# Rows of the first expert blocks picked on chip while the scatters run, and other work moved between engines

## What was changed

The expert stage gets a new way to the rows of its first three blocks. VectorE turns row numbers into one key per token and block, compares it with the numbers 0 to 255 and writes a 0/1 tile of 128 x 256 for each of the 16 token tiles; TensorE multiplies each token tile with it and sums the 16 in PSUM (`pick`, 32 products per block). The later blocks still come from DRAM, and only their loads wait for the scatters. In both attentions ScalarE and VectorE split all eight weight units. In the second attention GpSimd weighs and adds the gathered rows of batches 1 to 3, and VectorE keeps batch 0 and the statistics. The diff without its declarations:

```diff
@@ -621,11 +620,7 @@
                 pe.wait_ge({"Q": q_ready, "K": k_ready, "V": v_ready, "Z": z_ready}[kind], n + 1)
 
         def wait_unit(eng, kind, half):
-            i = units.index((kind, half))
-            if i < EARLY:
-                eng.wait_ge(unit_dve, i + 1)
-            else:
-                eng.wait_ge(unit_pool, i - EARLY + 1)
+            eng.wait_ge(unit_dve, units.index((kind, half)) + 1)
 
         def unit_halves(i):
             kind, half = units[i]
@@ -707,25 +702,6 @@
 
             @block.gpsimd
             def _(pool):
-                one, scale = (m.consts[:, i:i + 1] for i in range(2))
-
-                def split_unit(i):
-
-                    pool.wait_ge(unit_loaded[i], 16 * (1 if units[i][0] == O else KD))
-                    raw = staged(i)
-                    done = sum(3 if units[e][0] == Q else 2 for e in range(EARLY, i)) - (i - EARLY)
-                    if units[i][0] == Q:
-                        pool.tensor_tensor(raw, raw, scale.to_broadcast([P, KD * SIDE]), ALU.mult).then_inc(unit_step, 1)
-                        pool.wait_ge(unit_step, done + 1)
-                        done += 1
-                    hi, lo = unit_halves(i)
-                    raw = unit_raw(i)
-                    over = one.to_broadcast([P, KD * SIDE]) if units[i][0] == O else \
-                        one.rearrange("p (k n) -> p k n", k=1).to_broadcast([P, KD, SIDE])
-                    pool.tensor_tensor(hi, raw, over, ALU.mult).then_inc(unit_step, 1)
-                    pool.wait_ge(unit_step, done + 1)
-                    pool.tensor_tensor(lo, raw, as_f32(hi), ALU.subtract).then_inc(unit_pool, 1)
-
                 def norm_of(n, i):
 
                     j = place[i]
@@ -753,16 +729,23 @@
                     pool.wait_ge(x_mixed, TPB * (b - 1) + t + 1)
                     back.gather(pool, m, b, t)
 
+                def mix_of(b, t):
+
+                    tile = TPB * b + t
+                    row = m.x[:, tile, :]
+                    n = 2 * (tile - TPB)
+                    back.wait(pool, b, t)
+                    pool.tensor_tensor(back.rows[:, :, t, :], back.rows[:, :, t, :],
+                                       m.weight[:, :, tile:tile + 1].to_broadcast([P, 2, D]), ALU.mult).then_inc(x_weighted, 1)
+                    pool.wait_ge(x_weighted, n // 2 + 1)
+                    pool.tensor_tensor(row, row, back.rows[:, 0, t, :], ALU.add).then_inc(x_half, 1)
+                    pool.wait_ge(x_half, tile + 1)
+                    pool.tensor_tensor(row, row, back.rows[:, 1, t, :], ALU.add).then_inc(x_mixed, 1)
+
                 if first:
                     make_constants(pool, m, const_step, const_ready)
                     pool.wait_ge(const_ready, 1)
-                if first:
-                    root_of(0)
-                    split_unit(3)
-                else:
-                    split_unit(3)
-                    root_of(0)
-                split_unit(4)
+                root_of(0)
                 if returning:
                     gather(1, 0)
                     gather(1, 1)
@@ -772,8 +755,6 @@
                         root_of(b + 1)
                     for i in pool_norms:
                         norm_of(n, i)
-                    if n < 3:
-                        split_unit(n + 5)
                     if biased and n == 0:
                         add_bo(0)
                     if returning:
@@ -781,6 +762,15 @@
                             gather(b + 1, p + 2)
                         elif b + 2 < B and p >= NP - 2:
                             gather(b + 2, p - NP + 2)
+                        if b == 0:
+                            for t in mixed_at(1, p + 1):
+                                mix_of(1, t)
+                        elif p == NP - 1 and b + 2 < B:
+                            mix_of(b + 2, 0)
+                        elif p + 1 < TPB and b + 1 < B:
+                            mix_of(b + 1, p + 1)
+                        if b == 0 and p == NP - 1:
+                            mix_of(2, 0)
                     if biased and p == UT_AT[1] + 1 and b + 1 < B:
                         add_bo(b + 1)
 
@@ -831,7 +821,7 @@
 
                     ge(act, t_done, NTURN * (n - 1) + t_of[i][-1] + 1)
                     if n == 0 and i == 0:
-                        act.wait_ge(unit_pool, 2)
+                        act.wait_ge(unit_dve, 5)
                     for h in range(2):
                         act.activation(prob_tile(j, h), s_ps[i % 2][:, h, 0:width[j]], ACT.Exp, bias=negmax[:, j, h:h + 1],
                                        accum_out=sums[:, j, h:h + 1], scale=-1.0).then_inc(exp_ready, 1)
@@ -865,7 +855,8 @@
                 unit_hi_of(1)
                 if returning:
                     k_of(0)
-                    unit_hi_of(2)
+                    for i in range(2, 5):
+                        unit_hi_of(i)
                     ut_of(0, 0)
                     ut_of(0, 1)
                 else:
@@ -879,6 +870,9 @@
                 if returning:
                     for unit in range(TPB):
                         v_of(unit)
+                else:
+                    unit_hi_of(3)
+                    unit_hi_of(4)
                 for n in range(N):
                     b, p = divmod(n, NP)
                     if n >= 1:
@@ -901,6 +895,8 @@
                     exp_of(n, 3)
                     for q in t_of[0] + t_of[1]:
                         turn_of(n, q)
+                    if n < 3:
+                        unit_hi_of(n + 5)
                 for q in t_of[2] + t_of[3]:
                     turn_of(N - 1, q)
                 z_of(N - 1)
@@ -1033,6 +1029,12 @@
                                              ALU.mult, ALU.add).then_inc(x_mixed, 1)
                     dve.wait_ge(x_mixed, tile + 1)
                     chain.inc(dve.bn_stats(m.bn[:, tile, :], row))
+
+                def stats_of(b, t):
+
+                    tile = TPB * b + t
+                    dve.wait_ge(x_mixed, tile + 1)
+                    chain.inc(dve.bn_stats(m.bn[:, tile, :], m.x[:, tile, :]))
 
                 def aggregate(b):
 
@@ -1075,7 +1077,11 @@
                 if not returning:
                     k_of(0)
                     unit_lo_of(2)
-                q_of(0)
+                    q_of(0)
+                unit_lo_of(3)
+                unit_lo_of(4)
+                if returning:
+                    q_of(0)
                 for n in range(N):
                     b, p = divmod(n, NP)
                     more = n + 1 < N
@@ -1108,13 +1114,15 @@
                         norm_of(n, TPB - 1)
                     for q in t_of[0] + t_of[1]:
                         turn_of(n, q)
+                    if n < 3:
+                        unit_lo_of(n + 5)
                     if p == AFTER_AT and b >= 1:
                         after_batch(b - 1)
                     if b + 1 < B:
                         if returning:
                             if p < TPB:
                                 for t in mixed_at(b + 1, p):
-                                    mix_of(b + 1, t)
+                                    stats_of(b + 1, t)
                                 if p == TPB - 1:
                                     aggregate(b + 1)
                             elif p in (UT_AT[0] - 1, UT_AT[1] - 1):
@@ -1499,8 +1512,8 @@
             def _(sp):
                 def load_rows(j):
 
-                    if j >= 2:
-                        sp.wait_ge(turned, j - 1)
+                    if j >= PICKED + 2:
+                        sp.wait_ge(turned, j - PICKED - 1)
                     sp.dma_start(rows[:, j % 2, :, :],
                                  g.sent[BLOCK * j:BLOCK * j + BLOCK, :].rearrange("(i p) d -> p i d", p=P)) \
                         .then_inc(rows_loaded[j % 2], 16)
@@ -1511,9 +1524,6 @@
                     sp.dma_start(g.made[BLOCK * j:BLOCK * j + BLOCK, :].rearrange("(i p) d -> p i d", p=P),
                                  y_sb[:, j % 2, :, :]).then_inc(y_stored[j % 2], 16)
 
-                sp.wait_ge(scattered, 16 * 2 * NT)
-                load_rows(0)
-                load_rows(1)
                 for j in range(NBLOCK):
                     if 2 <= j + 2 < E:
                         if j >= 2:
@@ -1523,7 +1533,9 @@
                         g.load_w1(sp, j + 2)
                         sp.wait_ge(o_done, NF * (j + 1))
                         g.load_w2(sp, j + 2)
-                    if j + 2 < NBLOCK:
+                    if j + 2 == PICKED:
+                        sp.wait_ge(scattered, 16 * 2 * NT)
+                    if PICKED <= j + 2 < NBLOCK:
                         load_rows(j + 2)
                     if j >= 1:
                         store(j - 1)
@@ -1546,6 +1558,8 @@
                     pool.wait_ge(o_done, NF * (j - 1))
                     pool.indirect_dma_start(g.w2[:, par, :], None, g.w2_dram, index).then_inc(g.w2_fetched[par], 16)
 
```

(66 more changed lines are left out.)

## The computation

```python
x = x + attention0(layernorm(x), ctx)            # 16 heads of 64, causal, biases
# experts: the two best of 8 per token, 2048 tokens
logits = layernorm(x) @ Wg                       # 2048 x 8
top_vals, top_idx = top_k(logits, 2)
comb = softmax(top_vals) * alpha[top_idx]
for e in range(8):                               # only chosen tokens count
    hdn = layernorm(x, ln_w[e], ln_b[e])
    a = gelu_tanh(hdn @ fc1_w[e] + fc1_b[e])     # 256 -> 1024
    out += comb[:, e] * (a @ fc2_w[e] + fc2_b[e])  # 1024 -> 256
x = x + out
x = x + attention1(layernorm(x), ctx)            # 16 heads of 64, keys within 128 of the query
x = x + adapters(layernorm(x))
```

## Baseline

| what | value |
|---|---|
| time, median of 3 runs (lowest to highest) | 1531.79 us (1530.34 to 1534.7) |
| the profiled execution: time, span | 1530.32 us, 1528.6 us |
| mean granted TensorE clock | 0.924 |
| busy share: PE, DVE, ACT, POOL | 85%, 66%, 53%, 31% |
| `ex_y` products (L1674) in 23 blocks x 8 steps x 2 | 736 instructions, 190.8 us busy |
| `ex_h` products (L1661) | 1104 instructions |
| scatters (L1551) | 32 instructions on POOL, 32.3 us busy |

### One profiled run, no edit

The page is one execution under the profiler, slowest core; times in us unless marked ns, Lnnn a source line. Parts: engine busy times, 40 slices in busy tenths (PEclk is TensorE's granted clock), DMA queues, the critical chain, the costliest instruction groups (busy, mean ns, idle before and its releaser), DMA issues. The chain is left out here.

```text
span 1528.6 us, 25646 instructions
## 1 busy us (share of the span) xinstructions
PE 1292.5 (85%) x8910; PEld 1059.4 (69%) x8910; DVE 1010.9 (66%) x2687; ACT 808.0 (53%) x1922; POOL 476.2 (31%) x578
## 2 busy tenths in 40 slices
PE   4999999999996039889999917889999999996786
PEld 3777777777776038889999905677777777874564
DVE  5787888777775314445555445777788788785565
ACT  3566666666652115546666514456555556653663
POOL 3733223332221430012222144424224322223474
PEclk9999999999996559999999958899999999998897
DMA  8420000000003134645666321100000000000001
GB/s 168 133 98 1 4 12 1 2 2 2 1 1 118 56 100 159 228 171 209 217 218 217 108 89 49 35 1 19 12 1 22 9 1 1 2 1 11 8 26 51
DMA packets 58870, 97.96 MB, mean 64 GB/s; under 512 B 25316, under 2 KB 48376, under 8 KB 52760
## 3 DMA queue, kind: packets, MB, share of 16 engines
q1 hardware_dynamic: 46136, 52.69, 11.0%
q0 software_dynamic: 8816, 42.96, 8.0%
q10 hardware_dynamic: 3792, 0.67, 0.3%
HBM read 83.99 MB, written 19.45 MB: 68 GB/s over the span
## 5 line engine op out<-in xcount | busy, mean ns | idle before, releaser
L734 POOL TENSOR_TENSOR att_probs<-att_probs,att_rsum 128x384 f32<-128x384 f32 x320 | 216.7, 698 | 587.1 <-DVE att_rsum L988 586.5
L836 ACT ACTIVATE att_probs<-att_s,att_negmax 128x256 f32<-128x256 f32 (+3 forms) x512 | 264.4, 526 | 179.7 <-DVE att_negmax L983 179.7
L1227 PE MATMUL att_ring<-ident,att_probs 128*128 128x128 f32 x1280 | 177.9, 281 | 21.8 <-DVE att_z_lo L965 9.9
L1674 PE MATMUL ex_y<-g_w,ex_a 128*128 128x256 f32 x736 | 190.8, 382 | 0.0
L1227 PEld LDWEIGHTS att_ring<-ident,att_probs 128*128 128x128 f32 x1280 | 137.6, 141 | 65.4 <-issue 36.3
L1576 ACT ACTIVATE ex_a<-ex_h,g_small 128x256 f32<-128x256 f32 x184 | 87.1, 473 | 180.6 <-PE ex_h L1661 178.6
L1612 DVE TENSOR_TENSOR ex_w_lo<-g_w,ex_w_hi 128x512 fp32r<-128x512 f32 x92 | 101.9, 1109 | 102.3 <-ACT ex_w_hi L1568 98.8
L1244 PE MATMUL att_ring<-att_pT,att_v 128*64 128x256 f32 (+1 forms) x1536 | 156.4, 354 | 0.0
L848 ACT ACTIVATE att_pT<-att_ring 128x512 f32<-128x512 f32 (+1 forms) x192 | 98.1, 554 | 82.7 <-PE att_ring L1227 82.7
L1661 PE MATMUL ex_h<-ex_t_hi,ex_w_hi 128*128 128x256 f32 x368 | 137.4, 373 | 2.3 <-DVE ex_t_lo L1606 2.3
L1674 PEld LDWEIGHTS ex_y<-g_w,ex_a 128*128 128x128 f32 x736 | 128.2, 192 | 10.3
(11 more groups left out here) (300 smaller groups left out, 3017.6 us busy)
## 6 DMA issues: line engine op xcount, KB each, us to landing
g_w<-in_L_ffn_fc_w SPq DMA_DIRECT2D x16, 1024.0 KB, 7.3
ex_rows<-sent_rows SPq DMA_DIRECT2D x23, 256.0 KB, 5.8
made_rows<-ex_y SPq DMA_DIRECT2D x23, 256.0 KB, 2.4
x_sb<-in_x SPq DMA_DIRECT2D x4, 512.0 KB, 5.9
out<-x_sb SPq DMA_DIRECT2D x4, 512.0 KB, 2.9
sent_rows<-in_x SPq DMA_DIRECT2D x1, 1792.0 KB, 24.4
c_rows<-in_ctx SPq DMA_DIRECT2D x3, 512.0 KB, 5.3
g_small<-small_rows SPq DMA_DIRECT2D x8, 134.0 KB, 5.8
```

What stands on the lines that cost most here:

```text
L734: pool.tensor_tensor(prob_tile(j, h), prob_tile(j, h), rsum[:, j, h:h + 1].to_broadcast([P, width[j]]), ALU.mult).then_inc(pool_norm_ready, 1)
L836: act.activation(prob_tile(j, h), s_ps[i % 2][:, h, 0:width[j]], ACT.Exp, bias=negmax[:, j, h:h + 1], accum_out=sums[:, j, h:h + 1], scale ...
L1227: last = pe.transpose(bank_of("T", n, q)[:, P * s:P * s + P], prob_tile(j, h)[:, P * t:P * t + P], m.ident[:, :])
L1674: last = pe.matmul(y_ps[j % 2][:, i, :], a_sb[:, n % RING, cols], raw2[:, j % 2, s, :], start=(s == 0 and i == 0), stop=(s == NF - 1), ski ...
```

## Measured

Faster: a run takes 2.4% less time than it did.

| | before | after |
|---|---|---|
| time, median of 4 runs (lowest to highest), us | 1533.24 (1530.34 to 1537.09) | 1496.68 (1494.07 to 1497.9) |
| the profiled execution: time, span, us | 1530.32, 1528.6 | 1494.07, 1492.4 |
| mean granted TensorE clock | 0.924 | 0.949 |
| PE busy, us | 1292.5 | 1325.0 |

The ratio is 0.9758, with a 95% interval from 0.973 to 0.9785: 36.6 us fewer. TensorE does more work than before and ends sooner.

The account below looks back on a forecast made before the run. The prediction took TensorE to bound the expert stage except at its head. Gains of some 12 us there and 14 us in the second attention summed to 26 us, so 1506 us, range 1491 to 1522.

Parts of the forecast that it names:

- Head of the expert stage: Start of the expert stage: picks replace the 52.7 us wait for scattered rows; first hidden product near 531 us, 30 us earlier.
- The warmer clock: First block of the expert stage: the first pick also warms TensorE's clock, worth some 2.5 us.
- Price of a pick: Blocks 1 and 2 of the expert stage: picks cost 13.2 us each for 0.6 us of transposes, 25 us on TensorE.
- Waits in the early blocks: Early expert blocks: weight loads limit TensorE, busy 8.70 of 10 us; earlier loads and longer blocks hide about 5 us.
- Head of the second attention: TensorE's 14 us wait for normalised rows: without GpSimd's splits, additions on VectorE shorten from 2.10 us; gain about 7 us.
- Body of the second attention: Later batches' mixing leaves VectorE and GpSimd's norms no longer queue behind splits: about 7 us more.
- First attention: ScalarE and VectorE take on about 1.1 and 1.2 us per unit; the first attention about breaks even.
- The sum of 26 us: Whole kernel: 12 us from the expert stage plus 14 from the second attention, giving 1506 us.

## Afterwards

### Why the time came out at 1496.7 us, below the forecast of 1506

**Main cause.** The gain came almost wholly from VectorE's time in the two attentions, not from the rows picked on chip. The weight splits taken off GpSimd, made alone, took 19.3 us from the kernel before, the mixing of gathered rows moved to GpSimd 15.4 us, and the rows picked on chip 3.9 us. Together 38.6, against 36.6 for the whole change. The first two intervals overlap (15.0 to 23.5 us and 10.3 to 19.2), so which of them is larger is not settled. What the splits cost was VectorE's time. With nine such products per attention running on GpSimd again, for nobody's use, the changed kernel took 1513.5 us, 16.8 more, and two VectorE instructions that take 0.74 us took 3.83, ending 0.15 us behind GpSimd's. The Trainium skill, "SBUF — State Buffer", section "Who interferes with whom", says that an instruction holds the port pair these two engines share to its end and the other engine blocks until then; it names VectorE's two-port modes, and VectorE's instructions with two SBUF inputs beside a GpSimd instruction that reads SBUF. This case's traces agree: a `tensor_scalar` of 128x8 took 2.32 us in place of 0.16 beside a GpSimd product, while a copy out of PSUM that started with a GpSimd product of 1.89 us kept its 0.54.

**Head of the expert stage: right.** The forecast was a first hidden product 30 us earlier, with some 5 us of low clock in the first pick (the products that fetch a block's rows on chip). Measured from the row numbers on, it is 30.2 us, with a first pick of 15.5 us. The warmer clock behind it was put at 2.5 us: from the first hidden product to the rows of the next block TensorE took 6.3 us in place of 9.0.

**Price of a pick: right.** It was forecast at 13.2 us of TensorE for 0.6 us of transposes. The later picks last 13.98 us, 13.6 from start to start of what follows, and with the third pick left out the kernel took 1484.4 us, 12.3 fewer than with it. That pick covered no wait worth its price, since block 2's rows from DRAM came 2.33 us late. Of the 30.2 us at the head 23.3 were given back.

**Waits in the early blocks: wrong.** The forecast said that weight loads limit those blocks, and that earlier loads and longer blocks would hide 5 us. TensorE waited there for rows: 10.7 us in six waits before and 10.3 in five after. SyncE issues those rows when a block has ended, behind a 1 MB weight load and only 5.3 to 8.6 us ahead of their use, and the change leaves that so. Weight loads have a part in it, as the rows took 5.8 us to land beside them and 2.6 us where none was issued. But neither earlier loads nor longer blocks move the issue: in the later blocks rows issued 25.6 us ahead took 5.9 us to land and nothing waited. So the expert stage gained 7.0 us in the traces, not 12. No run issued the early rows sooner, so what that would be worth is not shown.

**Head of the second attention: right in size, half of it seen.** Forecast 7 us, measured 6.9. The mechanism that was read, additions stretched beside GpSimd's splits, gave 3.3 us (2.12 and 2.10 us became 0.48 and 0.47). Two operations on 128x4 that the forecast did not name gave 3.7, by the same blocking (1.86 and 2.20 us became 0.16 and 0.17).

**Body of the second attention: right direction, mis-sized term, one of its two mechanisms wrong.** It was put at 7 us, from the mixing that leaves VectorE and from GpSimd's norms freed from queueing behind splits. It gave 16.5. The norms had not queued: in the kernel before GpSimd was idle for 0.85, 6.68 and 10.0 us, waiting for VectorE, before the first norm behind each group of splits. One part of the gain is the same blocking: in the first three head pairs VectorE's two multiplications of probabilities took 2.79, 4.36 and 4.37 us before, 1.21, 0.73 and 1.84 after. With the splits moved alone the body gained 3.6 us. The other part is that VectorE's time lies on the loop there: each later tile whose mixing left VectorE saves about 0.95 us of its work (0.47 and 0.48), and eight such tiles shortened the second attention by 6.1 us with the mixing moved alone. All twelve gave 13.0 us there.

**First attention: a term put at nothing.** It was forecast to break even, by adding up about 1.1 and 1.2 us of new work per unit. It gave 6.7 us in the traces and 5.3 with the splits moved alone. The blocking read at the head of the second attention stands in the first as well (two operations that take 0.74 us took 4.46), and was not looked for. Of the 6.7 us, 1.7 came at its end, where the granted clock was 0.83 before and 1.00 after; the kernel with the mixing moved alone shows the same 1.7 us there, though its first attention is that of the kernel before, so this is spread between executions.

The sum of 26 us was 10.6 too small: 5 us too much for the early blocks, about 9 too few for the body of the second attention and about 7 too few for the first. The forecast of 1506 us came as near as it did partly because the first of these errors went the other way.

### What to carry to other kernels

Before costing work on GpSimd by its own length, look for VectorE instructions on SBUF that end together with a GpSimd instruction: their stretch is the real price, and it is paid wherever the two overlap on the critical path. Before putting a wait down to what the data queue carries, compare when the load is issued with when it is needed. When a mechanism is found at one place of a profile, go through every other place where the same pair of instructions meets. Work that fills a wait is worth its price only up to the wait: here the first pick earned 30 us, and the third cost 12. No run picked one block alone.

### What the runs showed of the hardware that was not expected

- A VectorE instruction that is blocked lasts until GpSimd's ends, however small it is: 128x4 took 1.86 and 2.20 us in place of 0.16 and 0.17 at the head of the second attention. Not every one is blocked: a `BATCH_NORM_STATS2` of 128x256 that started 0.23 us into a GpSimd product kept its 0.43 us.
- The blocking goes both ways. Indirect DMAs issued by GpSimd took 0.96 us alone and up to 1.98 beside VectorE's splits in the changed kernel.
- The same run of 64 products from a low clock took 15.50, 16.94 and 17.10 us in three kernels, and behind the same gap of about 2.5 us the clock was low in two of them and not in the third. The Trainium skill, "TensorE: Matmul & The Clock Gate", section "What's actually happening", says that the number of slow matmuls after a start varies from run to run; these three, though of different kernels, agree. It makes a part worth 4 us, as the picks are when made alone, hard to measure: ten runs lay between 1520.4 and 1533.7 us.
